# Routed part of a fused attention and mixture-of-experts kernel: first loads behind the row pads, output row numbers spread over three blocks, GpSimd's root ahead of its scatters

## The chip, the cores and the metric

The kernel runs on one core of one Trainium2 chip. Its time is the device time of one execution in microseconds (us). The median of the runs of the kernel before is the number to compare with. One further execution was taken with the hardware profiler; all rows below are from it.

## What is computed

For x of 8 sequences by 256 tokens by 512 features, and a context of the same shape:

```
x = x + attention(layernorm(x), context)      # scores cut to the 54 largest of 256, softmax, times context, times W_o
h = layernorm(x)
scores = softmax(h @ gate_w.T)                # 16 experts
topk_w, topk_ids = top_k(scores, 6)           # weights divided by their sum
out = sum over the 6 chosen experts e of w_e * (silu(g) * u) @ w2_e.T,   [g, u] = h @ w13_e.T
out = out + the same unit with the shared weights (two shared halves here)
x = x + out
```

Each expert has an inner width of 352. All matrix products are made of three products of rounded high and low parts (fp32r), which keeps fp32 accuracy.

## The kernel before, in words

**Work and its order.** 2048 tokens are 16 tiles of 128. A first stage runs over 8 batches of two tiles in a software pipeline written out by hand (`iteration(i)` on every engine): attention of batch i, the residual and second layernorm of batch i-1, router and shared unit of batch i-2, and for batch i-3 the places in the sorted buffer. Then the block stage: blocks 0 to 7 (`FIRST` = 8) are shared-unit blocks for the last four batches, blocks 8 and on are routed blocks of 128 rows that belong to one expert each, and 16 more blocks use the second half of the shared weights. For each block TensorE runs, in this order, `block_transpose(n + 1)` (L749), `hidden_transpose(n - 1)` (L771), `gate_up(n)` (L761, 24 matmuls of 352 columns) and `down(n - 1)` (L784, 9 matmuls of 512 columns). ScalarE makes the high parts (L935) and silu (L1025); VectorE makes the low parts (`tokens_lo`, `hidden_lo`, L1164), the hidden product (L1457, L1460), and takes the result (L1466 for a shared block, L1472 for a routed one).

**Sorted rows.** `scatter(b, t)` on GpSimd (L1683) writes the 128 rows of a tile six times, once for each chosen expert, to rows of `sorted_dram` that `idx` names. Eight batches give 96 such indirect DMAs. `sorted_dram` has a region for each expert; behind the last used row of each the sync engine writes 128 rows of zeros, the pads (L539, 16 of them, one for each expert, and one spare at L541). The first routed block may be loaded (`load_sorted`, L554) when all scatters and all pads have landed.

**Output rows.** `rows_y` holds for each token and choice the row of `y_dram` from which the last stage gathers results (L1802). It is worked out on VectorE at L1593 to L1600 in two halves of four steps, in the middle of the shared blocks, between block 5 and block 6.

**Weight sets.** `slots` has three places for split weights. Set 0 is the first shared half, set 1 expert 0, set 2 expert 1, and so on. Raw weights pass through the single buffer `raw`. Set 1 is split in four pieces by ScalarE and VectorE (`next_hi_piece`, `next_lo_piece`), set 2 and all later ones by GpSimd (`split_into`, L1758 and L1760). TensorE waits on `w_ready` for the set of a block. The raw weights of set 2 are loaded by the sync engine (L543 and L500) behind the pads.

**Roots.** The inverse standard deviation of both layernorms is a power of -0.5 on GpSimd (`root1`, `root2`, L1663 and L1665). ScalarE's `ln1_apply` (L953) waits for it, and it is the last step of ScalarE's iteration, so all that ScalarE does for the next iteration is queued behind it. In the iterations i = 3 and i = 4 GpSimd has `root1(i + 3)` between the two halves of `scatter(i - 3, .)`.

**A wait between batches of scatters.** At its start `scatter(b, 0)` waits until all twelve scatters of batch b-1 have landed:

```
if within(b - 1):
    pool.wait_ge(scattered[(b - 1) % XN2S], ((b - 1) // XN2S + 1) * (16 * TPB * TOPK))
```

The functions that the change touches:

## Time and profile before

| | us |
|---|---|
| median of 3 runs | 1206.38 (1205.79 to 1210.7) |
| the profiled execution, its own time | 1203.98 |
| its span, first to last instruction | 1202.2 |
| TensorE matmuls busy | 1119.6 (93% of the span) |
| VectorE / ScalarE / GpSimd busy | 562.2 / 320.9 / 577.1 |

How to read it: the first stage lasts until about 300 us, the shared blocks until about 355, the routed blocks until about 1083, the last 16 shared blocks until the end. TensorE is busy nearly everywhere, so that time is to be had only where it stands still, and where its granted clock is at the lower of its two levels (a clock of 0.50 in the rows is 1.2 GHz, 1.00 is 2.4 GHz). In a row of a timeline the bracket at its end tells how long the engine was idle just before it and what ended that.

### The profile page before, as it was taken

The numbers are of one execution on the slowest core, as the hardware profiler recorded it, in microseconds if no ns is written. First come the engines' busy times: TensorE is split into PE (matmuls) and PEld (weight loads), VectorE is DVE, ScalarE is ACT, GpSimd is POOL, SyncE is SP. The second block draws the span as 40 slices with busy tenths as digits, with TensorE's granted clock in tenths as the row PEclk, the third lists the DMA queues.
The fourth block names the chain that finished last, engine by engine and source line by source line (L and its number), as shares of the span: only waits on it lengthen the run. The fifth ranks groups of instructions, "written<-read, shape, count | busy, mean of one in ns | idle before, by whom it ended". The sixth has DMA issues, their size and how long they took to land.

```text
span 1202.2 us, 24627 instructions
## 1 busy us (share of the span) xinstructions
PE 1119.6 (93%) x6782; PEld 1042.7 (87%) x6783; DVE 562.2 (47%) x1442; ACT 320.9 (27%) x597; POOL 577.1 (48%) x368
## 2 busy tenths in 40 slices
PE   4679989977976999999999999999999999999998
PEld 4579988966966999999999999999999999999997
DVE  5668767785572434343434343434343434333332
ACT  4424545421421222222222222222222222122221
POOL 3542256456665454055044054143489888764400
PEclk9889998978987999999999999999999999999999
DMA  8345478684795442444242442442487977987821
GB/s 299 126 155 191 159 286 299 253 307 163 282 330 188 143 161 73 159 147 157 77 154 78 153 152 80 152 152 80 152 214 195 251 202 165 213 184 152 187 81 50
DMA packets 91208, 210.36 MB, mean 175 GB/s; under 512 B 10416, under 2 KB 10416, under 8 KB 88608
## 3 DMA queue, kind: packets, MB, share of 16 engines
q0 software_dynamic: 27024, 83.57, 25.2%
q1 hardware_dynamic: 48880, 98.51, 24.3%
q10 hardware_dynamic: 15264, 27.79, 6.3%
q8 instruction: 19, 0.31, 0.1%
q14 instruction: 21, 0.17, 0.0%
HBM read 113.76 MB, written 96.08 MB: 175 GB/s over the span
## 4 chain that ended last, share of the span: by engine, by line
PE 68%; POOL 2%; DMA 2%; issue 1%; DVE 0%; SPq 0%; ACT 0%; DVEq 0%; ACTq 0%; POOLq 0%
PE ps L761 39%; PE ps L784 21%; PE ps L749 5%; PE ps L771 3%; POOL sorted_dram L1683 2%; DMA sorted_dram<-xn_all,idx 1%; DMA acc<-y_dram,rows_y 0%; DMA y_dram<-arena 0%; DMA arena<-sorted_dram 0%; DVE tail L1164 0%; DVE acc L1466 0%; DVE arena L1472 0%; ACT tail L935 0%; SPq L546 0%; ACTq L1029 0%
## 5 line engine op out<-in xcount | busy, mean ns | idle before, releaser
L761 PE MATMUL ps<-slots,tail 128*128 (+1 forms) x3120 | 533.6, 326 | 0.0
L761 PEld LDWEIGHTS ps<-slots,tail 128*128 128x128 f32 x3120 | 499.5, 189 | 0.0
L784 PE MATMUL ps<-slots,tail 128*128 (+1 forms) x1170 | 290.5, 393 | 6.2 <-DVE tail L1164 6.2
L784 PEld LDWEIGHTS ps<-slots,tail 128*128 128x128 f32 x1170 | 216.8, 189 | 44.6 <-DVE tail L1164 6.8
L935 ACT ACTIVATE tail<-ps 128x512 fp32r<-128x512 f32 (+2 forms) x276 | 140.7, 558 | 301.2 <-PE ps L749 277.1
L1758 POOL CAST slots<-raw 128x4352 fp32r<-128x4352 f32 x16 | 62.9, 3934 | 307.6 <-PE ps L784 293.3
L1164 DVE TENSOR_TENSOR tail<-ps,tail 128x512 fp32r<-128x512 f32 (+2 forms) x276 | 165.7, 639 | 76.4 <-ACT tail L935 76.1
L1460 DVE SCALAR_TENSOR_TENSOR arena<-arena,weight,ps 128x352 f32<-128x352 f32 x106 | 61.5, 580 | 268.7 <-ACT arena L1025 268.7
L1802 POOL DMA_INDIRECT acc<-y_dram,rows_y x96 | 148.8, 1550 | 52.8 <-issue 30.6
L1025 ACT ACTIVATE arena<-ps 128x352 f32<-128x352 f32 x130 | 60.3, 464 | 412.2 <-PE ps L761 412.2
L1760 POOL TENSOR_TENSOR slots<-raw,slots 128x4352 fp32r<-128x4352 f32 x16 | 153.4, 9589 | 1.4
L1472 DVE COPY arena<-ps 128x512 f32<-128x512 f32 x106 | 73.4, 692 | 104.9 <-PE ps L784 104.9
L1683 POOL DMA_INDIRECT sorted_dram<-xn_all,idx x72 | 73.5, 1020 | 45.2 <-issue 27.1
L749 PEld LDWEIGHTS ps<-ident,arena 128*128 128x128 f32 x520 | 63.5, 139 | 33.0 <-DMA arena<-sorted_dram 12.3
L749 PE MATMUL ps<-ident,arena 128*128 128x128 f32 x520 | 78.6, 274 | 13.8 <-DMA arena<-sorted_dram 11.6
L631 PE MATMUL ps<-slots 128*128 128x256 f32 x384 | 53.4, 302 | 12.3 <-DVE slots L1164 12.3
L771 PE MATMUL ps<-ident,arena 128*128 128x128 f32 x390 | 64.2, 274 | 0.3 <-DVE arena L1457 0.3
L631 PEld LDWEIGHTS ps<-slots 128*128 128x128 f32 x384 | 51.8, 210 | 13.7 <-DVE slots L1164 10.4
L669 PE MATMUL ps<-slots,tail 128*128 128x512 f32 x192 | 48.9, 413 | 9.2 <-DVE tail L1164 6.8
L669 PEld LDWEIGHTS ps<-slots,tail 128*128 128x128 f32 x192 | 37.8, 200 | 18.4 <-DVE tail L1164 7.7
L653 PE MATMUL ps<-tail,slots 128*128 128x256 f32 x192 | 34.3, 353 | 16.8 <-DVE tail L1164 16.8
L653 PEld LDWEIGHTS ps<-tail,slots 128*128 128x128 f32 x192 | 32.7, 261 | 19.5 <-DVE tail L1164 19.4
(169 smaller groups left out, 847.8 us busy)
## 6 DMA issues: line engine op xcount, KB each, us to landing
y_dram<-zeros SPq DMA_DIRECT2D x14, 2048.0 KB, 13.7
arena<-sorted_dram SPq DMA_DIRECT2D x106, 264.0 KB, 2.7
y_dram<-arena ACTq DMA_DIRECT2D x106, 256.0 KB
raw<-w POOLq DMA_DIRECT2D x14, 1408.0 KB
raw<-w POOLq DMA_DIRECT2D x28, 256.0 KB
arena<-xn_dram SPq DMA_DIRECT2D x24, 256.0 KB, 3.4
sorted_dram<-zeros SPq DMA_DIRECT2D x17, 264.0 KB, 3.1
acc<-x SPq DMA_DIRECT2D x8, 512.0 KB, 8.8
```

What stands on the lines that cost most here:

```text
L631: mm = pe.matmul(ps_qo[:, j, :], w, a, start=n == 0, stop=n == len(prods) - 1)
L669: mm = pe.matmul(ps_proj[t], o, w, start=n == 0, stop=n == len(prods) - 1)
L749: mm = pe.transpose(ps_bx[:, c, :], xb[j][:, c * P:(c + 1) * P], ident[:, :])
L761: mm = pe.matmul(bank, a[:, c, :], slots[:, bass.ds(off + at, INNER)], start=c == 0 and part == 0 and w == 0, stop=c == KC - 1 and part == 1)
L771: mm = pe.transpose(ps_ht[:, c, :], hid[:, c * P:(c + 1) * P], ident[:, :])
L784: mm = pe.matmul(ps_y[j % 2], a[:, c, :], slots[:, bass.ds(off + at, D)], start=c == 0 and part == 0 and w == 0, stop=c == HC - 1 and part ...
L935: act.activation(dst, src, ACT.Copy).then_inc(done, 1)
L1164: dve.tensor_tensor(dst, src, f32(high), ALU.subtract).then_inc(done, 1)
L1472: dve.tensor_copy(ys[j % 2], ps_y[j % 2]).then_inc(y_taken, 1)
L1683: pool.indirect_dma_start(sorted_dram[:, :], bass.IndirectOffsetOnAxis(idx[:, 2 * b + t, k:k + 1], 0), rows_out[b % XN2S][:, t, :], None). ...
L1760: pool.tensor_tensor(slots[:, at + WSET:at + SLOT], raw[:, :], f32(slots[:, at:at + WSET]), ALU.subtract)\
L1802: pool.indirect_dma_start(acc[:, t, :], None, y_dram[:, :], bass.IndirectOffsetOnAxis(rows_y[:, t, k:k + 1], 0), compute_op=ALU.add)\
```

## The change

1. The sync engine issues the first two loads of sorted rows right behind the 16 pads; the raw weights of set 2 and the spare pad come behind these loads. The spare pad has a semaphore of its own, waited for ahead of the spare routed blocks.
2. The eight steps of the output row numbers leave their place behind shared block 5. They run in three portions (2, 3 and 3 steps) in the routed blocks 8, 9 and 10, behind the step that takes the result of the block before (7, 8 and 9). GpSimd waits for both halves before it splits set 2 (the third split).
3. On GpSimd `root1` goes ahead of both halves of `scatter`, and the wait of a batch's scatters for those of the batch before is gone.

```diff
+ROW_PARTS = 0, 2, 5, 8, 8
...
             for e in range(EXPERTS):
                 row = sp.value_load(pad_tab[0:1, e:e + 1], min_val=e * REGION, max_val=e * REGION + TOKENS)
                 sp.dma_start(sorted_dram[bass.ds(row, P), :], zeros).then_inc(padded, 16)
-            for m in range(1, UNROLL):
-                sp.dma_start(sorted_dram[bass.ds(row + m * P, P), :], zeros).then_inc(padded, 16)
-            sp.wait_ge(w_ready, 1 + READY)
-            sp.dma_start(raw[:, 0:W13], w13_v[:, 1, :]).then_inc(set2_in, 16)
-            load_down(raw[:, W13:WSET], w2_v, 1, set2_in)
...
             sp.wait_ge(tables_ready, 1)
-            sp.wait_ge(padded, 16 * (EXPERTS + UNROLL - 1))
+            sp.wait_ge(padded, 16 * EXPERTS)
...
                 for j in range(UNROLL):
                     load_sorted(g * UNROLL + j, j, first=True)
+            sp.wait_ge(w_ready, 1 + READY)
+            sp.dma_start(raw[:, 0:W13], w13_v[:, 1, :]).then_inc(set2_in, 16)
+            load_down(raw[:, W13:WSET], w2_v, 1, set2_in)
+            for m in range(1, UNROLL):
+                sp.dma_start(sorted_dram[bass.ds(row + m * P, P), :], zeros).then_inc(spare_padded, 16)
...
+            sp.wait_ge(spare_padded, 16 * (UNROLL - 1))
             used = load_used(sp)
...
-            for half in range(2):
-                part = idx[:, half * half_t:(half + 1) * half_t, :].rearrange("p t k -> p (t k)")
...
             for n in range(6, FIRST):
                 front(n, n % UNROLL)
...
+            def output_rows(half, part):
...
                     take_y(n - 1, (j - 1) % UNROLL, None if j < 3 else 16)
+                for part in range(*ROW_PARTS[j:j + 2]):
+                    output_rows(part // 4, part % 4)
...
                 if t == 0:
                     pool.wait_ge(idx_ready, b + 1)
-                    if within(b - 1):
-                        pool.wait_ge(scattered[(b - 1) % XN2S], ((b - 1) // XN2S + 1) * (16 * TPB * TOPK))
...
-                if i == -2:
+                if within(i + 3) and i != -1:
                     root1(i + 3)
                 if within(i - 3):
                     scatter(i - 3, 0)
-                if within(i + 3) and i >= 0:
-                    root1(i + 3)
...
                     scatter(b, t)
+            pool.wait_ge(rows_y_ready, 2)
             split_into(2, 2 * SLOT)
```

In the rows of instructions below, line numbers of the kernel before are those of the listing; the changed kernel's own are a few lines higher (its pads are L541, its first loads L551, the steps of the row numbers L1603 to L1610, its roots L1671 and L1673, its scatters L1689, the split L1762). "waits" names the semaphores that an instruction waits for.

The sync engine from the last pad to the second load of sorted rows, before:

```order
L539 DMA sorted_dram<-zeros 128x528
L541 ISA
L541 DMA sorted_dram<-zeros 128x528
L543 DMA raw<-w 128x2816 [waits w_ready]
L500 DMA raw<-w 128x512 x2
L500 DMA raw<-w 96x512
L561 UNCONDITIONAL_BRANCH [waits scattered0,scattered1,y_filled,scattered2,padded,tables_ready]
L546 TENSOR_LOAD row_tab
L546 ISA x2
L554 ISA [waits bx_mm]
L554 DMA arena<-sorted_dram 128x528
```

And now:

```order
L541 DMA sorted_dram<-zeros 128x528
L558 UNCONDITIONAL_BRANCH [waits scattered0,scattered1,y_filled,scattered2,padded,tables_ready]
L543 TENSOR_LOAD row_tab
L543 ISA x2
L551 ISA [waits bx_mm]
L551 DMA arena<-sorted_dram 128x528
```

The loads of raw weights and the spare pad no longer stand between the last pad and the wait; they follow the second load.

GpSimd in iteration i = 4, from the split of a context batch to the next one, before:

```order
L1651 TENSOR_TENSOR slots<-raw,slots 128x1024 [waits ct_split]
L1683 DMA sorted_dram<-xn_all,idx 35072x528 [waits sel_ready,idx_ready,scattered0]
L1683 DMA sorted_dram<-xn_all,idx 35072x528 x5
L1663 TENSOR_TENSOR rstd<-ve,neghalf 128x2 [waits ln1_var,xn_ready]
L1665 TENSOR_TENSOR shift<-negm,rstd 128x2 [waits pool_step]
L1683 DMA sorted_dram<-xn_all,idx 35072x528 x6
L1657 CAST slots<-raw 128x1024 [waits ctx_n_in,o_mm]
```

And now:

```order
L1659 TENSOR_TENSOR slots<-raw,slots 128x1024 [waits ct_split]
L1671 TENSOR_TENSOR rstd<-ve,neghalf 128x2 [waits ln1_var,xn_ready]
L1673 TENSOR_TENSOR shift<-negm,rstd 128x2 [waits pool_step]
L1689 DMA sorted_dram<-xn_all,idx 35072x528 [waits idx_ready,sel_ready]
L1689 DMA sorted_dram<-xn_all,idx 35072x528 x11
L1665 CAST slots<-raw 128x1024 [waits ctx_n_in,o_mm]
```

The root of the first layernorm stands ahead of all twelve scatters, and the first of them has no `scattered` among its waits. The same holds for i = 3, and the wait is gone from the scatters of all batches.

VectorE in the routed blocks 8 and 9 of the changed kernel, from the result of block 7 to that of block 8; before, the same stretch was this without its rows of L1603 and L1606, which stood behind shared block 5:

```order
L1469 TENSOR_TENSOR acc<-ps,acc 128x512 [waits down_mm]
L1603 TENSOR_TENSOR x<-idx,blocks_m 128x720 [waits dve_step]
L1606 TENSOR_TENSOR x<-x,skipped 128x720 [waits dve_step]
L1167 TENSOR_TENSOR tail<-ps,tail 128x512 [waits bx_hi]
L1167 TENSOR_TENSOR tail<-ps,tail 128x384 [waits ht_hi]
L1479 TENSOR_LOAD ready_tab
L1479 ISA x2
L1482 ISA [waits hid_ready,bx_hi]
L1482 COPY weight<-arena 128x1
L1463 SCALAR_TENSOR_TENSOR arena<-arena,weight,ps 128x352 [waits weight_kept,ht_mm,silu_ready]
L1475 COPY arena<-ps 128x512 [waits down_mm]
```

The steps stand between the result of one block and the low parts of the next; the second and third portion stand likewise behind the results of blocks 8 and 9.

## Rows read from the trace of the kernel before

**Rows 1.** Waits of the engines, 290 to 385 us: us in total, times, longest
```profile
PE ps L749 <- DMA arena<-sorted_dram: 11.6, 1, 11.6
...
PE ps L784 <- DVE tail L1164: 4.8, 1, 4.8
```

**Rows 2.** Timeline of TensorE around the start of the routed blocks
```profile
354.80 4.21 PE L784 MATMUL ps<-slots,tail 128*128 128x512 f32 x9 [4.80 <-DVE tail L1164]
370.60 1.12 PE L749 MATMUL ps<-ident,arena 128*128 128x128 f32 x4 [11.59 <-DMA arena<-sorted_dram]
```

**Rows 3.** Chain that ended last, in order of time: start us, us, what
```profile
358.77 8.17 DMA sorted_dram<-xn_all,idx
...
367.89 2.67 DMA arena<-sorted_dram
```

**Rows 4.** Timeline of GpSimd, first scatters of batches 6 and 7, and two long ones
```profile
322.45 0.96 POOL L1683 DMA_INDIRECT sorted_dram<-xn_all,idx  x1 [3.67 <-issue]
...
341.58 0.96 POOL L1683 DMA_INDIRECT sorted_dram<-xn_all,idx  x1 [3.95 <-issue]
...
347.30 1.67 POOL L1683 DMA_INDIRECT sorted_dram<-xn_all,idx  x1 [0.30 <-issue]
...
350.54 1.87 POOL L1683 DMA_INDIRECT sorted_dram<-xn_all,idx  x1 [0.30 <-issue]
```

**Rows 5.** Timeline of the sync engine: all 16 pads, and the last one alone
```profile
332.84 21.60 SPq L539 DMA_DIRECT2D sorted_dram<-zeros  x16
...
354.11 0.33 SPq L539 DMA_DIRECT2D sorted_dram<-zeros  x1
```

**Rows 6.** Line L539, the pads: from issue to landing
```profile
DMA to landing us min/median/max: 2.6/3.0/3.5
```

**Rows 7.** Line L1683, 337 to 360 us, the last 13 scatters: issue to landing
```profile
DMA to landing us min/median/max: 3.8/4.3/9.6
```

**Rows 8.** Windows: busy of PE, PEld, DVE, ACT, POOL; PEclk, DMA share, GB/s
```profile
333.00:337.00 4.00, 4.00 (x23) 3.53 (x22) 2.87 (x14) 1.35 (x2) 3.09 (x4) 1.00 0.95 366
```

**Rows 9.** Timeline of VectorE: first half of the output row numbers
```profile
346.69 1.44 DVE L1593 TENSOR_TENSOR x<-idx,blocks_m 128x720 f32<-128x720 int32 x1
348.16 0.91 DVE L1596 TENSOR_TENSOR x<-x,skipped 128x720 f32<-128x720 f32 x1
349.10 0.90 DVE L1598 TENSOR_REDUCE x<-x 128x48 f32<-128x720 f32 x1
350.04 0.21 DVE L1600 TENSOR_TENSOR rows_y<-idx,x 128x48 int32<-128x48 int32 x1
```

**Rows 10.** Timeline of VectorE: variance of batch 6's first layernorm
```profile
147.84 0.15 DVE L1177 TENSOR_SCALAR ve<-mv 128x2 f32<-128x2 f32 x1
```

**Rows 11.** Timeline of ScalarE: layernorm applied, batches 6 and 7
```profile
160.81 1.52 ACT L953 ACTIVATE arena<-acc,shift,rstd 128x512 f32<-128x512 f32 x2 [2.81 <-POOL shift L1665]
...
197.78 1.52 ACT L953 ACTIVATE arena<-acc,shift,rstd 128x512 f32<-128x512 f32 x2 [2.43 <-POOL shift L1665]
```

**Rows 12.** Timeline of TensorE: attention times context, in iterations 4 and 5
```profile
163.59 3.13 PE L653 MATMUL ps<-tail,slots 128*128 128x256 f32 x24 [3.27 <-DVE tail L1164]
...
200.56 5.49 PE L653 MATMUL ps<-tail,slots 128*128 128x256 f32 x24 [2.88 <-DVE tail L1164]
```

**Rows 13.** Windows, columns as in rows 8
```profile
200.00:204.00 4.00, 3.44 (x16) 3.45 (x17) 4.00 (x15) 3.44 (x7) 3.03 (x4) 0.50 1.04 410
```

**Rows 14.** Timeline of VectorE: low parts for routed blocks 10 and 8
```profile
386.73 1.16 DVE L1164 TENSOR_TENSOR tail<-ps,tail 128x512 fp32r<-128x512 f32 x2 [0.38 <-ACT tail L935]
```

**Rows 15.** Timeline of TensorE: `down` of block 8, first `gate_up` of expert 1
```profile
390.07 2.22 PE L784 MATMUL ps<-slots,tail 128*128 x9
...
419.45 4.09 PE L761 MATMUL ps<-slots,tail 128*128 x24
```

**Rows 16.** Timeline of GpSimd: split of set 2
```profile
367.96 3.81 POOL L1758 CAST slots<-raw 128x4352 fp32r<-128x4352 f32 x1 [8.23 <-DMA raw<-w]
371.86 9.56 POOL L1760 TENSOR_TENSOR slots<-raw,slots 128x4352 fp32r<-128x4352 f32 x1
```

29 lines of the change are left out of this document (16 added, 13 removed).

## The prediction, written before the changed kernel ran

> **What bounds the kernel now.** I read the waits first, then TensorE's timeline at the longest of them, the chain that ended last, the timelines of the engines that feed it, and last the first stage, where the root is moved. TensorE is the bound behind 370 us; what the change can win is where it stands still ahead of that. The longest wait of all is for the first load of sorted rows, 11.6 us, and just ahead of it `down(5)` waits 4.8 us for VectorE [rows 1]. So TensorE does one `down` (4.21 us) in the 16.4 us of waits that end at 370.60 [rows 2]. The chain says what the load waits for: the last scatter is issued at 358.77 and needs 8.17 us to land (366.94); the sync engine then needs 0.95 us to the load's issue at 367.89, and the load 2.67 us [rows 3]. The 4.8 us for VectorE are the row numbers' time, but they lie inside the wait for the scatters: without them TensorE would only wait longer for the load.
>
> **First loads, scatters and pads.** Three things let the last scatter go earlier.
> - The wait for the batch before is gone. It held the first scatter of batch 6 for 3.67 us and that of batch 7 for 3.95 us [rows 4]; the trace puts both to "issue", but the usual gap is 0.30, and both stand at a change of batch, as the code has it. 3.37 + 3.65 = 7.0 us.
> - Two scatters took 1.67 and 1.87 us instead of 0.96 [rows 4], beside the first step of each half of the row numbers (1.44 us, at 346.69 for the first half; the second half begins behind its last step at 350.04 [rows 9]). With these steps gone: 0.71 + 0.91 = 1.6 us.
> - The raw weights of set 2 no longer travel beside the last scatters. The last 13 scatters landed in 3.8 to 9.6 us, median 4.3 [rows 7]; I take the median for the last one.
>
> The last scatter is then issued at 358.77 - 8.6 = 350.2. Scatters (264 KB each, one in 1.26 us, 214 GB/s) and pads (264 KB, one in (354.11 - 332.84)/15 = 1.42 us, 191 GB/s [rows 5]) together ask for 405 GB/s while the window with both moved 366 at a DMA share of 0.95 [rows 8]. Over the 17.4 us that they now run together the queues fall behind by 39 x 17.4 = 0.68 MB, 1.9 us. So the last scatter lands at about 350.2 + 4.3 + 1.9 = 356.4. The pads alone then leave 175 GB/s free, which takes the remainder away in 3.9 us, by 354.1.
>
> **The pads become the last wait.** The sync engine's pads are not moved: the last one is issued at 354.11 [rows 5] and takes 3.0 us (2.6 to 3.5) [rows 6]: 357.1. From there 0.95 us of the sync engine, 0.1 for the waits that it now passes later, 2.67 for the load: TensorE starts at 360.85 instead of 370.60. **Gain 9.75 us.** The bounds: if the last scatter still needed 8.17 us and 1.9 of backlog, 360.3 + 3.7 = 364.0, a gain of 6.6; if the pad took 2.6, 10.15. The value is near the upper end because the 8.17 belongs to the one scatter that shared the DMA engines with 2.2 MB of weights. TensorE still stands still for 8.7 us and restarts at the lower clock, as before: `down(5)`, after only 4.80 us of idling, took 4.21 us [rows 2] against 2.22 at the full clock [rows 15]. I count no change there.
>
> On the long scatters I weigh a rule. The rows show that a scatter beside the first step, a `tensor_tensor` with two inputs in SBUF, lasts until 0.84 us after that step (346.69 + 1.44 + 0.84 = 348.97 = 347.30 + 1.67) [rows 4, 9]. The Trainium skill (SBUF, Who interferes with whom) says otherwise: such an instruction contends only with GpSimd's reads, and the writing of descriptors needs the write side. By that page the 1.6 us would stay, the last scatter would land at 358.0, behind the pads, and the gain would be 8.85 instead of 9.75.
>
> **The root ahead of the scatters.** The variance of batch 6 is ready at 147.99 [rows 10], yet ScalarE applies the layernorm at 160.81, after 2.81 us of waiting for GpSimd, and for batch 7 at 197.78 after 2.43 us [rows 11]. GpSimd stood at its first scatter, waiting for `idx`, with the root queued behind six scatters. Queued behind `ln1_apply` on ScalarE is the high part of the probabilities, for which VectorE waits and then TensorE: idle 3.27 us at 163.59 and 2.88 us at 200.56 [rows 12]. Both are longer than ScalarE's waits, so all of these come back: **2.81 + 2.43 = 5.2 us**, with 0.5 us of idling left each time. Bounds: 0, if another input of VectorE is just as late, and 6.1, all of the idling. The rest of the stage hangs on this loop of ScalarE, VectorE and TensorE, so it moves forward as a whole, the scatters of batches 5 to 7 with it, and the 9.75 add to it. What is late next is TensorE itself.
>
> **The clock behind the second of these waits.** At 200.56 the 24 matmuls take 5.49 us, at 163.59 the same 24 take 3.13 [rows 12]; the granted clock is 0.50 in 200 to 204 us [rows 13], the lower level (1.2 GHz), after 2.88 us of idling. With only 0.5 us of idling ahead the clock should stay up: **2.4 us**. Bounds: 2.4, or -3 if a later gap, which kept its clock before, now loses it. The Trainium skill (TensorE: Matmul & The Clock Gate, What's actually happening) says that the activity window runs free of the program; the trace agrees, as 3.27 us of idling cost no clock and 2.88 did [rows 12]. By that page this term is partly chance.
>
> **What is added.** VectorE's steps in the routed blocks: 1.44 + 0.91 = 2.35 us in block 8, 0.90 + 0.21 + 1.44 = 2.55 in block 9, 0.91 + 0.90 + 0.21 = 2.0 in block 10 [rows 9], little more with the gaps between (2.4, 2.5, 2.0 from start to start). VectorE is free from 386.35 and starts its low parts at 386.73 [rows 14]; with the steps it starts at 388.85 at the latest and ends at 390.0, just when `down` of block 8 starts, at 390.07 [rows 15]. So nothing, or 0.1 us in each of two blocks. I take 0.
>
> The third split, in the old time: the last step ends behind the result of block 9. A block is about 6.66 us (4.09 and 2.22 of matmuls [rows 15], and the transposes). Two blocks after 386.35 is 399.7, plus 2.0: 401.7. The split takes 3.81 + 9.56 us and 0.1 between [rows 16]: set 2 is ready at 415.2. TensorE wants it for the first `gate_up` of expert 1 at 419.45 [rows 15]. Its cover is 4.2 us, and since both ends move with TensorE, the earlier start doesn't change that. Set 3 follows with some 8 us of loading (the wait for set 2's was 8.23 [rows 16]) and 13.5 of splitting, ready at 437, and is wanted one expert, some six blocks or 40 us, behind set 2. Each further set has 40 us of blocks for 22 us of work, so GpSimd catches up. Cost 0. The second load is wanted a block after the first, the raw weights and the spare pad much later.
>
> **The sum.** 9.75 + 5.2 + 2.4 = 17.4 us. The profiled execution took 1203.98, which gives 1186.6; the median of the runs is 2.4 above it, so I predict **1189.0**. About 0.5% (6 us) is what a measurement can tell from no change.
>
> **Rivals.**
> - *The DMA engines hold the start.* Pads and scatters at 405 GB/s against 366 moved: if they land 3 us or more later than I say, or the first load shares its time with the set 2 weights. For it: a share of 0.95 [rows 8] and landings up to 9.6 us [rows 7]. Against it: the weights stand behind the loads now. It gives 6.6 instead of 9.75: 1192. Chance 0.15.
> - *The clock falls elsewhere.* The window of the rule above is shifted against every gap between 200 and 305 us. One more stretch at the lower clock instead of one less: 2.4 + 3 us given back, 1194.5. As well one less again: 1186. Chance 0.15.
> - *The root was not what ScalarE waited for in effect,* because another input is as late. Then neither the 5.2 nor the 2.4 come, 1196.6. Against it: VectorE and TensorE are idle over the whole wait. Chance 0.07.
> - *The third split comes too late, and the kernel is slower.* It now starts behind VectorE's steps, which go at the pace of TensorE's blocks. From 4.2 us of delay on, each us is one at the end; 21.6 us of delay, three blocks, would eat the gain, and four blocks (26.6 us) would give 1211.4. Nothing in the rows makes VectorE three blocks late. Chance 0.02, and with a smaller delay (one block, 1191.5) 0.03.
> - *The change wins at one place only,* as the pads' landing is not shortened by anything it does and moves later. That is the first rival in a stronger form; down to 1198. Chance 0.02.
>
> **Chances.** My forecast, 1186 to 1192: 0.56. The cases above fill the rest. The range that holds 8 in 10 is 1184 to 1195. Faster by over 0.5%: 0.96; within 0.5%: 0.02; slower: 0.02.
>
> **What would show it.** In the new profile: no gap over 0.5 us between scatters of different batches, and the last issued about 8.6 + 7.6 us earlier than 358.77; the first sorted load waiting for pads, not scatters, in the chain; TensorE idle 8 to 9 us ahead of its first routed transposes, which start near 353.3 (360.85 less 7.6). ScalarE's L953 not waiting for GpSimd in batches 6 and 7, and the 24 matmuls near 193 us at 3.1 us. No wait of TensorE for set 2, the split ending about 4 us ahead of it. I am wrong if TensorE waits at expert 1's first block, if the last scatter lands behind the last pad, or if the stage up to 300 us is shorter by less than 5 us.

## The result, and the profile after

| | before | after |
|---|---|---|
| median of 4 runs, us | 1206.09 (1205.77 to 1210.7) | 1189.62 (1189.39 to 1194.95) |
| ratio, 95% interval | | 0.9865 [0.9829, 0.9902] |
| the profiled execution, its own time and span | 1203.98, 1202.2 | 1194.95, 1193.3 |
| TensorE / VectorE / ScalarE / GpSimd busy | 1119.6 / 562.2 / 320.9 / 577.1 | 1117.2 / 560.6 / 320.4 / 575.1 |

The changed kernel is 16.5 us faster, where 17.4 had been forecast; in a repeat on another chip (a1 below) it was 13.5. The profiled execution of before was 2.1 us below its median and that of after is the slowest of its four, so the two spans differ by 8.9 us only. Single executions of one kernel differ by up to 5.6 us in this table, so a step has to be judged in its own stretch and, where it is small, over several profiles.

**The restart of TensorE.** The chain that ended last, in order of time (start us, us, what), of the changed kernel; between the rows left out stand the sync engine's steps:

```profile
351.49 2.07 DMA sorted_dram<-zeros
...
354.41 2.72 DMA arena<-sorted_dram
357.17 1.11 PE ps L752 x4
```

The timeline of its sync engine:

```profile
329.19 22.63 SPq L541 DMA_DIRECT2D sorted_dram<-zeros  x16
354.41 1.49 SPq L551 DMA_DIRECT2D arena<-sorted_dram  x2
356.14 0.34 SPq L562 DMA_DIRECT2D raw<-w  x1
...
358.26 0.40 SPq L565 DMA_DIRECT2D sorted_dram<-zeros  x1
```

And the timeline of its GpSimd: one of the three long scatters (and the VectorE instruction beside it), the last scatter, and the third split:

```profile
326.80 1.29 DVE L1499 TENSOR_TENSOR slots<-raw,slots 128x1088 fp32r<-128x1088 f32 x1 [0.48 <-ACT slots L938]
326.96 1.97 POOL L1689 DMA_INDIRECT sorted_dram<-xn_all,idx  x1 [0.31 <-issue]
...
344.99 0.96 POOL L1689 DMA_INDIRECT sorted_dram<-xn_all,idx  x1 [0.31 <-issue]
...
390.28 3.83 POOL L1762 CAST slots<-raw 128x4352 fp32r<-128x4352 f32 x1 [44.33 <-DVE rows_y L1610]
394.19 9.56 POOL L1764 TENSOR_TENSOR slots<-raw,slots 128x4352 fp32r<-128x4352 f32 x1
```

The last 16 scatters, from issue to landing, where [rows 7] had 4.3 and up to 9.6:

```profile
DMA to landing us min/median/max: 3.8/4.8/5.1
```

In [rows 3] the load waited for the last scatter. Now the last scatter is issued at 344.99, lands within 5.1 us, and the load waits for the last pad, 351.49 + 2.07 = 353.56. The raw weights stand behind the two loads. Between the batches no wait for landings is left; the first scatter of batch 6, at 314.22, waits 1.23 us for `idx`, where I had said that no such gap would be over 0.5.

TensorE around the restart, where [rows 2] had 4.80 and 11.59 us of waiting, and the first routed blocks:

```profile
346.25 2.21 PE L787 MATMUL ps<-slots,tail 128*128 128x512 f32 x9
357.17 1.11 PE L752 MATMUL ps<-ident,arena 128*128 128x128 f32 x4 [8.71 <-DMA arena<-sorted_dram]
...
358.58 5.43 PE L764 MATMUL ps<-slots,tail 128*128 128x352 f32 x24
...
377.16 2.21 PE L787 MATMUL ps<-slots,tail 128*128 x9
380.53 0.63 PE L752 MATMUL ps<-ident,arena 128*128 128x128 f32 x4 [1.16 <-issue]
...
391.84 2.21 PE L787 MATMUL ps<-slots,tail 128*128 x9
394.88 0.63 PE L752 MATMUL ps<-ident,arena 128*128 128x128 f32 x4 [0.84 <-issue]
...
408.91 4.09 PE L764 MATMUL ps<-slots,tail 128*128 x24
```

Two things are to be seen. `down(5)` (the product with the second weights for block 5), now at 346.25, waits for nothing and runs at the full clock, so the whole idle time is in one piece of 8.71 us and TensorE restarts at the lower clock: 24 matmuls of `gate_up` in 5.43 us instead of 4.09. And behind `down(8)` and `down(10)`, where the passes of blocks 9 and 11 end, TensorE stands still for 1.16 and 0.84 us, which no row of before shows. The last row is the first `gate_up` of expert 1, 5.2 us behind the end of the third split (394.19 + 9.56 = 403.75); it waits for nothing.

VectorE ahead of the first of these two stops:

```profile
372.76 0.69 DVE L1469 TENSOR_TENSOR acc<-ps,acc 128x512 f32<-128x512 f32 x1 [0.98 <-PE ps L787]
373.37 1.44 DVE L1603 TENSOR_TENSOR x<-idx,blocks_m 128x720 f32<-128x720 int32 x1
374.84 0.91 DVE L1606 TENSOR_TENSOR x<-x,skipped 128x720 f32<-128x720 f32 x1
375.66 1.15 DVE L1167 TENSOR_TENSOR tail<-ps,tail 128x512 fp32r<-128x512 f32 x2
```

The low parts (L1167) end at 376.81, 0.35 us ahead of `down(8)` at 377.16. That is in time for `down(8)`, and yet the transposes behind it come late.

**The first stage.** TensorE's attention times context (L656) in the iterations 4 and 5, and its projection (L672) in iteration 6, of the changed kernel; the last row is the load wait of a shared block, which comes up below:

```profile
160.99 3.13 PE L656 MATMUL ps<-tail,slots 128*128 128x256 f32 x24 [0.35 <-DVE tail L1167]
...
195.39 3.13 PE L656 MATMUL ps<-tail,slots 128*128 128x256 f32 x24 [0.35 <-DVE tail L1167]
...
234.73 7.34 PE L672 MATMUL ps<-slots,tail 128*128 128x512 f32 x24 [2.47 <-DVE tail L1167]
...
303.80 1.11 PE L752 MATMUL ps<-ident,arena 128*128 128x128 f32 x4 [1.05 <-DMA arena<-xn_dram]
```

The same projection, and `down(3)`, in the kernel before:

```profile
242.41 5.74 PE L669 MATMUL ps<-slots,tail 128*128 128x512 f32 x24 [2.46 <-DVE tail L1164]
...
335.59 2.31 PE L784 MATMUL ps<-slots,tail 128*128 128x512 f32 x9
```

Of the idle times of 3.27 and 2.88 us in [rows 12] 0.35 is left each time, and the second group of 24 is back at 3.13 us. The 2.4 us that its clock brought are partly given back one iteration later: after an idle time of the same length (2.47 and 2.46 us) the projection takes 7.34 us instead of 5.74; the granted clock there is 0.65, as the row of that window shows (columns as in [rows 8]):

```profile
234.00:238.00 4.00, 3.27 (x9) 2.55 (x10) 3.56 (x13) 0.00 (x0) 3.61 (x4) 0.65 0.51 191
```

ScalarE's L956 for batch 7 now stands without a wait in its row, where [rows 11] had 2.43 us:

```profile
192.61 1.51 ACT L956 ACTIVATE arena<-acc,shift,rstd 128x512 f32<-128x512 f32 x2
```

### The profile page after: what moved, and what is told of

Read it like the earlier page. It is cut to its first block, busy times and chain, and to the rows that moved or that the text cites. A ratio compares the mean times of both kernels' runs of the same rounds, so it can differ in the third digit from the quotient of the medians.

```text
span 1193.3 us, 24620 instructions
## 1 busy us (share of the span) xinstructions
PE 1117.2 (94%) x6782; PEld 1039.4 (87%) x6783; DVE 560.6 (47%) x1442; ACT 320.4 (27%) x597; POOL 575.1 (48%) x368
## 4 chain that ended last, share of the span: by engine, by line
PE 86%; DVE 3%; issue 3%; DMA 3%; SPq 2%; POOL 2%; ACT 1%; DVEq 0%; ACTq 0%; POOLq 0%
PE ps L764 40%; PE ps L787 22%; PE ps L752 5%; PE ps L672 4%; PE ps L634 4%; PE ps L774 3%; PE ps L711 3%; PE ps L656 2%; PE ps L604 2%; SPq L540 1%; POOL sorted_dram L1689 1%; PE ps L695 1%; DVE tail L1167 1%; DMA arena<-xn_dram 1%; PE ps L737 1%
## 5 line engine op out<-in xcount | busy, mean ns | idle before, releaser
L1762 POOL CAST slots<-raw 128x4352 fp32r<-128x4352 f32 x16 | 63.0, 3935 | 310.9 <-PE ps L787 245.2
L1167 DVE TENSOR_TENSOR tail<-ps,tail 128x512 fp32r<-128x512 f32 (+2 forms) x276 | 165.6, 639 | 69.2 <-ACT tail L938 68.9
L1807 POOL DMA_INDIRECT acc<-y_dram,rows_y x96 | 148.9, 1551 | 54.2 <-issue 30.9
L752 PEld LDWEIGHTS ps<-ident,arena 128*128 128x128 f32 x520 | 63.5, 140 | 35.1 <-issue 10.1
L752 PE MATMUL ps<-ident,arena 128*128 128x128 f32 x520 | 79.2, 275 | 15.1 <-DMA arena<-sorted_dram 8.7
L1689 POOL DMA_INDIRECT sorted_dram<-xn_all,idx x72 | 71.5, 992 | 37.0 <-issue 20.1
L672 PE MATMUL ps<-slots,tail 128*128 128x512 f32 x192 | 50.6, 424 | 9.2 <-DVE tail L1167 6.8
L672 PEld LDWEIGHTS ps<-slots,tail 128*128 128x128 f32 x192 | 38.9, 206 | 19.1 <-DVE tail L1167 8.0
L774 PEld LDWEIGHTS ps<-ident,arena 128*128 128x128 f32 x390 | 47.0, 142 | 2.0 <-DVE arena L1460 1.8
L656 PE MATMUL ps<-tail,slots 128*128 128x256 f32 x192 | 31.1, 330 | 11.4 <-DVE tail L1167 11.4
## 6 DMA issues: line engine op xcount, KB each, us to landing
y_dram<-zeros SPq DMA_DIRECT2D x14, 2048.0 KB, 13.5
```

The lines of the kernel that those rows point to most:

```text
L672: mm = pe.matmul(ps_proj[t], o, w, start=n == 0, stop=n == len(prods) - 1)
L752: mm = pe.transpose(ps_bx[:, c, :], xb[j][:, c * P:(c + 1) * P], ident[:, :])
L774: mm = pe.transpose(ps_ht[:, c, :], hid[:, c * P:(c + 1) * P], ident[:, :])
L1167: dve.tensor_tensor(dst, src, f32(high), ALU.subtract).then_inc(done, 1)
L1689: pool.indirect_dma_start(sorted_dram[:, :], bass.IndirectOffsetOnAxis(idx[:, 2 * b + t, k:k + 1], 0), rows_out[b % XN2S][:, t, :], None). ...
L1807: pool.indirect_dma_start(acc[:, t, :], None, y_dram[:, :], bass.IndirectOffsetOnAxis(rows_y[:, t, k:k + 1], 0), compute_op=ALU.add)\
```

## Three stretches, by which all kernels are compared

The span varies by several us with what happens ahead of 160 us, which the change doesn't touch. So I cut TensorE's time at three marks. **A** runs from the end of the work ahead of iteration 4's attention times context to the start of `down(3)` (before: 335.59 - (163.59 - 3.27) = 175.27): mainly the root's part. **B** runs from there to the restart (370.60 - 335.59 = 35.01): loads, scatters, pads. **C** runs from the restart to the end of the span (1202.2 - 370.6 = 831.6): the row numbers in the routed blocks, the third split, and the clock of the restart. One profile stands behind each row; the times and ratios are those of the timed runs, against the kernel before on the same chip.

| kernel | root ahead | row numbers | A | B | C | time, us | ratio |
|---|---|---|---|---|---|---|---|
| before | no | at block 5 | 175.3 | 35.0 | 831.6 | 1206.1 | 1 |
| after | yes | routed blocks | 171.3 | 25.2 | 836.1 | 1189.6 | 0.9865 |
| a1 after, again | yes | routed blocks | 169.6 | 26.0 | 834.5 | 1192.0 | 0.9882 |
| a2 no batch wait | no | at block 5 | 178.4 | 30.9 | 832.8 | 1202.4 | 0.9970 |
| a3 loads only | no | at block 5 | 176.4 | 29.7 | 834.1 | 1201.4 | 0.9958 |
| a4 root only | yes | at block 5 | 168.7 | 36.6 | 835.5 | 1198.9 | 0.9927 |
| b1 rows in the gap | yes | ahead of `front(7)` | 168.8 | 25.7 | 832.8 | 1187.6 | 0.9842 |
| b2 rows back | yes | at block 5 | 171.2 | 24.9 | 832.0 | 1189.7 | 0.9847 |
| b3 pads early | yes | routed blocks | 169.0 | 23.2 | 835.3 | 1187.7 | 0.9830 |
| b4 no root | no | routed blocks | 176.3 | 26.0 | 835.5 | 1199.8 | 0.9938 |
| c1 pads early, rows back | yes | at block 5 | 168.8 | 23.9 | 832.0 | 1186.6 | 0.9852 |
| c2 pads early, gap | yes | ahead of `front(7)` | 168.8 | 23.8 | 832.9 | 1188.4 | 0.9861 |
| c3 batch wait back | yes | routed blocks | 168.6 | 27.7 | 835.6 | 1192.4 | 0.9887 |
| c4 split not held | yes | routed blocks | 169.2 | 25.1 | 851.2 | 1206.8 | 0.9995 |

A is 175.3 to 178.4 in the four kernels without the root's move (mean 176.6) and 168.6 to 171.3 in the ten with it (mean 169.4): **7.2 us**, for which I had forecast 5.2 + 2.4 = 7.6. In the changed kernel's own profile A is only 4.0 us shorter than in that of before. Cut once more, at the router's matmuls (L695, 293.48 us in the changed kernel, L692 at 299.12 before), the first part is 138.8 to 142.2 us without the root's move and 132.0 to 133.1 with it, 7.8 us apart in the mean. The second part, up to `down(3)`, is 36.1 to 36.9 us in twelve kernels, but 38.5 in the changed kernel's profile and 38.2 in b2's. There TensorE waited 1.52 us for VectorE's hidden product and then 1.05 us (0.64 in b2) for the rows of a shared block, the row of 303.80 above. These 2 us are no effect of the change: a1 is the same kernel and has 36.5.

C is 834.5 to 836.1 in the five kernels whose row numbers are in the routed blocks behind a held split, and 831.6 to 834.1 in seven of the eight others, with a4 (835.5) as the exception: **2.8 us** between the means of the five and of the seven (835.4 and 832.6), 2.5 with a4 counted. Some 0.4 of it, by an estimate from the rows of `gate_up`, is the restart of b2 and c1 at the full clock (4.10 us instead of 5.43), told below.

## The experiments

**a1, the changed kernel again,** with no edit.

> The changed kernel once more, five rounds. Its own theory (the pads end the wait; the terms 5.2, 2.4 and 9.8 us): 1188 to 1190 us, 16 to 17.5 below the kernel before; the restart of TensorE behind its long wait at 353 to 354 us if the shared blocks keep the 7.6 us of the first stage, at 357 if about 4 us are given back again between 295 and 305 us. The rival (that the 4 us given back there are fixed, since the first stage's gain meets a load that lands no earlier) says 357 in this profile too, and a total gain of at most 13.5 us in the profile.

Measured: 1192.03 us (1190.59 to 1193.8), ratio 0.9882 [0.9863, 0.9900]. The gain is 13.5 us. The restart, the two stops behind `down(8)` and `down(10)` (1.13 and 0.84 us) and the pads (16 in 23.22 us) are there again. The projection that took 7.34 us took 5.74 here, and the second one behind it, at 286.53, 7.32 instead of 5.78. The rival's number came for the restart (357.38), but not its reason: nothing is given back ahead of `down(3)` here (36.5 us from the router's matmuls, as before); this execution was 1.2 us later than the other at the first mark, and its B is 0.7 longer.

**a2, the kernel before without the batch wait alone.**

```diff
-                    if within(b - 1):
-                        pool.wait_ge(scattered[(b - 1) % XN2S], ((b - 1) // XN2S + 1) * (16 * TPB * TOPK))
```

> The kernel before with nothing changed but the wait of a batch's scatters for those of the batch before, which is gone. My theory: the last scatter is issued 7 us earlier, at about 351.8, ahead of the weights of set 2, so it lands in about 5 us; the spare pad (issued 354.65, 3.8 to land) then ends the wait at 358.5, and the first load follows at 359.5: 8 us less than before, 1198. The rival (the row numbers and the weights beside the last scatters matter as much as the wait) says 5 us or less, 1201.

Measured: 1202.36 us, 0.9970 [0.9956, 0.9985]: 3.2 us, and B shorter by 4.1. The forecast of 8 us was too high, and the rival, 5 us or less, was nearer. The chain in front of the restart shows where the rest went; the first row is VectorE's last low part of set 1, the second the issue of the raw weights, the third the first load of sorted rows:

```profile
355.45 1.21 DVE slots L1496
356.68 0.41 SPq L543
...
359.90 6.84 DMA arena<-sorted_dram
```

The scatters were done in time, but the sync engine may issue the weights only when set 1 is split (`w_ready`), and VectorE ends that behind the row numbers, at 356.66. It then issued 2.2 MB of weights until 358.9, and the load, at 359.90, landed in 6.84 us instead of 2.67 [rows 3]. The wait was in the way, but alone its removal only hands the stop to the order of the loads.

**a3, the kernel before with the sync engine's new order alone** (its part of the change, except that the spare pad stands ahead of the raw weights here, not behind them; both are behind the first two loads).

> The kernel before with only the sync engine's order changed: first loads behind the 16 pads, then the weights of set 2 and the spare pad. My theory: the scatters are issued as before, the last at 358.8, but land in 4 to 5 us instead of 8.2, so the restart comes 3 to 4 us earlier: 1202 to 1203. The rival (DMA queues hold the start, the weights are no burden) says no change: 1206.

Measured: 1201.36 us, 0.9958 [0.9942, 0.9974]: 4.2 us, and B shorter by 5.3. The end of the wait, in the chain:

```profile
358.59 2.73 DMA sorted_dram<-xn_all,idx
...
362.26 2.74 DMA arena<-sorted_dram
```

The last scatter, issued at nearly the same time as before, lands in 2.73 us instead of 8.17 [rows 3]. So the 8.17 was the weights' doing, as I had taken it.

**a4, the kernel before with the root's move alone.**

```diff
-                if i == -2:
+                if within(i + 3) and i != -1:
                     root1(i + 3)
                 if within(i - 3):
                     scatter(i - 3, 0)
-                if within(i + 3) and i >= 0:
-                    root1(i + 3)
```

> The kernel before with only the root of the first layernorm ahead of the scatters. My theory: 5.2 us of waiting and 2.4 us of lower clock come back by 210 us, and all of it reaches the end, 1198 to 1199. The rival (part is given back between 295 and 305 us, where a load of a shared block behind the weights of set 1 holds TensorE) says 3.5 to 4 us in the end, 1202.

Measured: 1198.91 us (1193.82 to 1202.99), 0.9927 [0.9901, 0.9953]: 6.6 us. A is 6.5 shorter than before's. B is 1.6 longer, as the two batch waits are 4.39 and 4.58 us here, 1.3 more together than in [rows 4]: part of the lead is given back where the scatters wait for their own landing. The stretch that the rival named, between the router's matmuls and `down(3)`, is 36.7 us against 36.5 before, so nothing is lost there.

**b1, the row numbers in VectorE's idle time ahead of shared block 7,** with no steps in the routed blocks.

```diff
             for n in range(6, FIRST):
+                if n == 7:
+                    for part in range(8):
+                        output_rows(part // 4, part % 4)
                 front(n, n % UNROLL)
...
-                for part in range(*ROW_PARTS[j:j + 2]):
-                    output_rows(part // 4, part % 4)
```

> The changed kernel, with the eight steps of the output row numbers moved once more: behind the result of shared block 5, ahead of VectorE's low parts for routed block 8, where VectorE stood idle for 9.9 us. My theory of the stalls behind blocks 9 and 11 (VectorE's steps delay ht_lo, and TensorE's sequencer has the loop's branch and table reads behind that down): both stalls, 1.3 and 1.0 us, go, and the restart stays where it was, so 2.4 us less than the changed kernel's 1192.0: 1189.6. The rival (these stalls are instruction fetch or chance, like those near 1000 us) says they stay, 1192.

Measured: 1187.58 us, 0.9842 [0.9815, 0.9869]. TensorE's timeline at the restart and behind `down(8)` and `down(10)`:

```profile
351.44 1.11 PE L752 MATMUL ps<-ident,arena 128*128 128x128 f32 x4 [9.26 <-DMA arena<-sorted_dram]
...
371.98 2.22 PE L787 MATMUL ps<-slots,tail 128*128 x9
374.04 0.60 PE L752 MATMUL ps<-ident,arena 128*128 128x128 f32 x4
...
385.30 2.22 PE L787 MATMUL ps<-slots,tail 128*128 x9
387.36 0.60 PE L752 MATMUL ps<-ident,arena 128*128 128x128 f32 x4
```

No stop is left: the transposes stand 2.06 us behind the start of `down`, against 3.37 and 3.04 in the changed kernel (380.53 - 377.16, 394.88 - 391.84). So the steps in the routed blocks cause both stops, 1.31 + 0.98 = 2.3 us. The trace shows it plainly; the ratio is 0.0040 below a1's, but the two intervals overlap, so the runs alone would not prove it.

**b2, the changed kernel with the row numbers back at shared block 5,** in one piece of eight steps.

> The changed kernel with the row numbers back at their old place, between shared blocks 5 and 6. If the pads end the wait, as the chain of the changed kernel says, the scatters have some 4 us to spare: the last one is issued 1.6 us later, TensorE restarts where it did, and with no steps in the routed blocks the time is 2.4 us less than the changed kernel's: 1189.6. The rival (the steps' removal from the scatters is what made the first load early) says 1.6 us more on the start, and 1191 or above.

Measured: 1189.69 us, 0.9847 [0.9820, 0.9875]. TensorE ahead of the restart:

```profile
350.70 3.84 PE L787 MATMUL ps<-slots,tail 128*128 128x512 f32 x9 [4.79 <-DVE tail L1167]
356.43 0.66 PE L752 MATMUL ps<-ident,arena 128*128 128x128 f32 x4 [1.89 <-DMA arena<-sorted_dram]
...
357.17 4.10 PE L764 MATMUL ps<-slots,tail 128*128 128x352 f32 x24
```

`down` waits 4.79 us for VectorE again, and the restart is not later for it: B is 24.9, against 25.2 and 26.0. And TensorE restarts at the full clock: 4.10 us for the 24 matmuls instead of 5.43. `down` cuts the idle time in two here, and only 1.89 us are left behind it; it runs at the lower clock itself (3.84 us instead of 2.21), but into a wait. The cut alone is not enough: in before, a2 and a3 `down` cuts the idle time too, 11.59, 7.50 and 6.22 us are left, and the same 24 matmuls take 4.91 to 5.81 us. One scatter took 1.65 us again. Taking the row numbers out of the shared blocks has thus bought nothing at the restart: they lay in the shadow of the pads. That holds with the new order of the loads; in a2, with the old one, they were on the chain.

**b3, pads earlier:** the load of shared block 7 goes behind the sixth pad instead of ahead of the first.

```diff
-            for n in range(4, FIRST):
+            for n in range(4, FIRST - 1):
                 load_block(n, xn2_v, INSIDE * TPB + n, n % UNROLL)
             sp.wait_ge(pads_ready, 1)
             for e in range(EXPERTS):
+                if e == 6:
+                    load_block(FIRST - 1, xn2_v, INSIDE * TPB + FIRST - 1, (FIRST - 1) % UNROLL)
```

> The changed kernel with the load of shared block 7 moved from ahead of the pads to behind the sixth pad, so that the pads start about 5 us earlier. If the pads end the wait, TensorE restarts earlier until the scatters end it: the last scatter of the changed kernel's profile is issued at 345.0 and takes 4.8 us, 349.8 against the pads' 353.6, so 3 to 4 us less, 1188.5; DMA load may add to the scatters' landing. The rival (the DMA engines bound both, not the sync engine's issue) says at most 1 us less, 1191.

Measured: 1187.74 us (1186.24 to 1188.2), 0.9830 [0.9804, 0.9857]. B is 23.2, 2.0 shorter than after's and 2.8 shorter than a1's. The pads end the wait of the changed kernel, and whatever brings them forward brings the restart forward, until the scatters are last again: with the pads and the row numbers moved (c1) the chain has a scatter of 5.21 us in front of the load.

**b4, the changed kernel with the root where it was** (the reverse of a4's diff).

> The changed kernel with the root of the first layernorm back between the halves of the scatters. My theory: ScalarE waits again for 2.8 and 2.4 us, TensorE is idle over 2.8 us twice and loses its clock in one of the two or both; 6 to 8 us more than the changed kernel, 1198 to 1200. The rival (much of the root's gain is lost again to lower clock behind other gaps) says 3.5 to 4.5 us, 1196.

Measured: 1199.79 us, 0.9938 [0.9918, 0.9959], 7.6 us below before, against 13.5 to 16.5 with the root. Both stops of [rows 12] are back, 3.25 and 2.88 us, with 4.48 and 5.49 us for the 24 matmuls behind them, and A is 176.3. The root's move is worth 6 to 9 us by the medians, 7.2 by A, and adds to the rest.

**c1 and c2, pads early together with b2's and with b1's place of the row numbers.**

> The changed kernel with the load of shared block 7 behind the sixth pad (as in the run before) and with the row numbers back between shared blocks 5 and 6. If what the two showed apart adds up: the first load some 2.5 us earlier (the pads), no stalls behind blocks 9 and 11 (2.4 us), and TensorE back at the full clock at once, since the delay of down(5) splits its idling in two (1.4 us): 1186 minus nothing for the scatters, or 1185 to 1186 beside 1189.7 for the changed kernel with the rows back alone. The rival (the row numbers now lie on the scatters, which end the wait) says 1.5 us more, 1187.

> As the one before, but with the row numbers in VectorE's idle time behind shared block 5's result. The idle time is 7.9 us there now and the steps take 6.9, so nothing waits for them; TensorE restarts at the lower clock: 1 to 1.5 us above the other, about 1185 to 1187 beside 1187.6 for the changed kernel with the steps there alone. The rival (the steps' end delays VectorE's low parts for block 8) says 1188.

Measured: c1 1186.57 us (1183.91 to 1189.73), 0.9852 [0.9828, 0.9876]; c2 1188.42, 0.9861 [0.9841, 0.9880]. TensorE in c1:

```profile
345.62 4.21 PE L789 MATMUL ps<-slots,tail 128*128 128x512 f32 x9 [4.80 <-DVE tail L1169]
350.29 0.95 PE L754 MATMUL ps<-ident,arena 128*128 128x128 f32 x4 [0.45 <-DMA arena<-sorted_dram]
...
351.32 4.10 PE L766 MATMUL ps<-slots,tail 128*128 128x352 f32 x24
```

In c1 TensorE waits only 0.45 us behind `down`, and the restart is at the full clock. In c2 it waits 7.29 us and restarts at the lower one (5.41 us), as said; the first `gate_up` starts 1.40 us behind the transposes there, against 1.41 in b1, so the rival's delay of the low parts does not show. c1 has the lowest median of all and b3 the lowest ratio; the intervals of b1, b2, b3, c1 and c2 overlap, so there is no order among them that the runs show.

**c3, the changed kernel with the batch wait back.**

> The changed kernel with the wait of a batch's scatters for those of the batch before put back. The last scatter is issued 6.5 to 7 us later, near 351.7, and lands in about 3 us since the pads are then past: 354.8 to 356 against the pads' 353.6. So 1 to 3 us more than the changed kernel's 1192, 1193 to 1195. The rival (the wait was worth its whole 7 us) says 1199.

Measured: 1192.41 us, 0.9887 [0.9866, 0.9909]. GpSimd waits 3.76 and 3.86 us at the two changes of batch, the last scatter ends the wait for the load, and B is 27.7. By the ratio it can't be told from the changed kernel (a1, 0.9882); only the stretch shows the cost. By B the batch wait costs 1.7 to 2.4 us in the finished kernel, where it cost 4.1 when removed alone (a2): the pads take over.

**c4, the changed kernel without GpSimd's wait for the row numbers** ahead of the third split.

```diff
-            pool.wait_ge(rows_y_ready, 2)
             split_into(2, 2 * SLOT)
```

> The changed kernel without GpSimd's wait for the row numbers ahead of the third split. The wait's own cost is nothing by my sum (set 2 ready 4 us ahead of TensorE's need); the split then runs beside VectorE's steps of two inputs, each of which may wait for a part of the split or hold it. If they collide, VectorE's low parts come late and TensorE stalls for some us: 1192 or more. If nothing collides: the same, 1192. The rival (the late split costs time somewhere) says less than 1190.

Measured: 1206.75 us (1202.05 to 1208.83), 0.9995 [0.9976, 1.0014]. **Without this one line the gain is gone.** GpSimd:

```profile
365.64 9.54 POOL L1764 TENSOR_TENSOR slots<-raw,slots 128x4352 fp32r<-128x4352 f32 x1
...
384.37 3.85 POOL L1762 CAST slots<-raw 128x4352 fp32r<-128x4352 f32 x1 [6.62 <-issue]
388.30 10.49 POOL L1764 TENSOR_TENSOR slots<-raw,slots 128x4352 fp32r<-128x4352 f32 x1
```

VectorE at the same time:

```profile
369.80 6.61 DVE L1603 TENSOR_TENSOR x<-idx,blocks_m 128x720 f32<-128x720 int32 x1
...
377.26 1.15 DVE L1167 TENSOR_TENSOR tail<-ps,tail 128x512 fp32r<-128x512 f32 x2
...
384.45 4.98 DVE L1603 TENSOR_TENSOR x<-idx,blocks_m 128x720 f32<-128x720 int32 x1
389.36 1.14 DVE L1167 TENSOR_TENSOR tail<-ps,tail 128x512 fp32r<-128x512 f32 x2
...
395.58 3.97 DVE L1606 TENSOR_TENSOR x<-x,skipped 128x720 f32<-128x720 f32 x1
```

And TensorE:

```profile
378.55 4.20 PE L787 MATMUL ps<-slots,tail 128*128 x9 [4.79 <-DVE tail L1167]
...
390.74 4.20 PE L787 MATMUL ps<-slots,tail 128*128 x9 [3.33 <-DVE tail L1167]
```

The step L1603, 1.44 us by itself, started beside GpSimd's `TENSOR_TENSOR` and ended at 376.41, 1.23 us behind the end of that (375.18). The next, at 384.45, started beside the cast and ended at 389.43, 1.21 us behind the cast's end (388.22). L1606 at 395.58 ended at 399.55, 0.76 us behind 398.79. So VectorE's instruction seems to have stood still until GpSimd's was done, rather than to have run slower: what was left behind that end is nearly its whole time alone (1.2 of 1.44, 0.76 of 0.91). Of the two splits, the one that met the end of a step and the start of another took 10.49 us instead of 9.54. The Trainium skill (SBUF, Who interferes with whom) states just this pair: a VectorE instruction with two inputs in SBUF contends with a GpSimd instruction that reads SBUF. The rows agree, with 5.2, 3.5 and 3.1 us of standing still (against 1.44, 1.44 and 0.91 alone), and L1167 at 389.36, whose first input is in PSUM, took 1.14 us beside the second split, no more than without it (1.15 at 377.26). C grew by 15.1 us against after: from one `down` to the next it took 11.6, 12.2, 11.2 and 8.2 us instead of 6.7, 8.0, 6.7 and 7.7, together 14.2 of them, partly standing still and partly at the lower clock behind it.

## Why the prediction held, and where it did not

**Loads, scatters and pads (9.75 us): right, in mechanism and in size.** B shrank by 9.8 us (9.1 in a1). The pads end the wait, the last scatter lands earlier than they do, the idle time is 8.71 us where I had said 8.7, and the restart is at the lower clock. Within it small misses cancel. In the time of before (3.65 us are to be added: `down(3)` starts at 335.59 there and at 331.94 here) the last pad was issued at 355.1 instead of 354.1, as 16 pads took 22.63 us instead of 21.60 beside the scatters; and it landed in 2.07 us instead of 3.0. The last scatter was issued 10.1 us earlier (344.99 + 3.65 = 348.6 against 358.77), where I had said 8.6. The backlog of the DMA queues that I had worked out shows nowhere: no scatter near the end took over 5.1 us.

**The long scatters (1.6 us within that): the hold is real, the size did not matter.** The two beside the row numbers are gone, and three others are long, beside the low parts of the next set's weights (L1499, also a `tensor_tensor` with two inputs in SBUF). The one at 326.96 ended at 328.93, which is 0.84 us behind the end of L1499 (326.80 + 1.29), the same 0.84 as in [rows 4, 9]; those at 334.30 and 342.27 likewise. I had overlooked that before had three of this kind as well, of 1.27, 1.62 and 1.98 us at 331.31, 345.38 and 355.24, beside its L1496. In all profiles it is only an instruction that already runs when the issue begins that holds it: the 84 issues behind 305 us in which one began more than 0.12 us into the issue took 0.96 us. The Trainium skill (SBUF, Who interferes with whom) takes it, by inference, that such an instruction leaves the writing of descriptors alone. The rows show the issue held all the same. Whether the writing is held, or GpSimd's reading of `idx` ahead of it, they don't tell apart. And b2 shows that the time was worth nothing, since the scatters were no longer last.

**The root (5.2 us) and the clock behind it (2.4 us): right in mechanism, and within 0.4 us in size over all profiles, which is partly luck:** 7.2 in A for 7.6, 7.8 up to the router's matmuls. By the rows that part is 5.4 us of idling, 1.3 of clock at iteration 4, 2.1 at iteration 5 and -0.9 at iteration 6, 7.9 together, all as differences of the means without and with the move. The clock terms ahead of and behind the one that I had were missing from my sum. The clock term came in full at iteration 5, in all ten profiles, and 1.3 to 1.6 us of it were given back at the projection of iteration 6 in nine of them (7.06 to 7.34 us instead of 5.74), all but a1. (Without the root's move it was lost there in a2 alone, 7.37 us.) This is the rival "the clock falls elsewhere", at half the 3 us that I had priced it at. Against it, the 3.13 us at iteration 4 in the profile of before was the short end of what it can be: in a2, a3 and b4 the same 24 matmuls behind the same 3.26 us of idling took 5.49, 4.51 and 4.48. One profile can't price a clock term; the two errors had opposite signs. In the two profiles of the result both went against the change. The rule that I weighed there, of the Trainium skill (TensorE: Matmul & The Clock Gate, What's actually happening), says that the chip's window of activity runs free of the program; the rows are in accord with that, as 2.5 us of idling in the same place of the same kernel were followed by 7.34 us (after) and 5.74 us (a1).

**The added steps (0 us): wrong.** This is the step that failed: "with the steps it starts at 388.85 at the latest and ends at 390.0, just when `down` of block 8 starts", "I take 0". They cost 2.3 us in TensorE's rows, in both profiles of the changed kernel, and 2.5 to 2.8 in C; b1 shows the stops gone. I had asked whether VectorE is done when `down` starts; it is, by 0.35 us. But the engine's sequencer, which takes the instructions in order and holds the waits, is ahead of that. The order of its work in the loop of two blocks, cut from the kernel:

```python
def group(g, start=0, static=None):
    before = static if static is not None else slot_of(g * UNROLL - 1)
    for j in range(start, UNROLL):
        ...
            here = slot_of(n)
            sets = sets_of(n)
        block_transpose(n + 1, (j + 1) % UNROLL)
        hidden_transpose(n - 1)
        ...
        gate_up(n, j, here)
        down(n - 1, j - 1, before)
```

`down` waits for `ht_lo`, the low parts. Only then can its nine matmuls be issued. At the end of a pass the loop's branch and three table reads follow (`slot_of` twice, `sets_of`), in the middle of a pass two, and then the transposes. From the end of the low parts to the first transposes it took 380.53 - 376.81 = 3.72 us and, the second time, 394.88 - 391.19 = 3.69; in a1, b3, b4 and c3 it was 3.68 to 3.73, each time. In before the low parts were ready 2.2 us ahead of `down` (387.89 against 390.07), which with `down`'s own 2.05 us is enough to hide 3.7. For `down(9)`, in the middle of the loop, they were ready 1.6 us ahead (383.57 against 385.18), just enough, and nothing was lost. That the sequencer's lead is what counts is borne out by these equal leads and by b1; whether the branch, the table reads or the issue of the nine matmuls takes the most of it was not measured, nor whether the lead would be shorter in the middle of the loop.

**The third split (0 us): right.** Ready 5.2 us ahead of expert 1's first block, where I had 4.2. What the prediction does not see is why GpSimd is made to wait for the row numbers at all. I costed the wait and found it harmless; c4 shows that it is the step that makes the spread affordable: without it the kernel is where it was before. The rival in which the third split makes the kernel slower had the right pair of engines and the wrong direction.

**The sum.** By mean stretches 7.2 + 9.4 - 2.8 = 13.8 us; the timed runs gave 16.5 and 13.5. That the first measurement fell 0.6 us from the forecast is thus part luck: 2.8 us of cost that I had at nothing lie within what chips and executions differ by. Of what I had said would show it, two more things came out otherwise. The first routed transposes started at 357.17, not near 353.3, as the first stage had gained 3.65 us instead of 7.6 by `down(3)` in that profile. And the last scatter was issued 13.8 us earlier than in before, not 16.2. I had called myself wrong if the stage up to 300 us were shorter by less than 5; it was by 5.6.

**What stays open.** Why the clock falls behind one idle time of 2.5 us and not behind another of the same length: it went either way in the same kernel (after 7.34, a1 5.74 us). The stops of up to 1.7 us that TensorE shows between 900 and 1100 us under "issue", 2.1 us in sum in before, 2.9 in after, 1.6 in a1, 1.2 in b1: they vary from execution to execution, and I have no experiment on them. C is 835.5 in a4, 3.9 us above before's: these stops account for 2.0 of it (4.1 us in sum) and the 24 matmuls of the restart for 0.7 (5.63 us against 4.91); the rest I have not followed.

## What to carry to other kernels

Several waits that end at nearly the same time are worth the difference to the next one, not their length: the order of the loads alone gave 4.2 us, the batch wait alone 3.2, and the row numbers' move nothing (b2), because the pads stand close behind the scatters; so find the wait that is second to last before costing an edit. When work is put into a loop's slack, measure the slack to where the sequencer of the waiting engine must have its semaphore, not to the start of the waiting instruction: here 3.7 us ahead of the next loop's first matmul. Keep two-input VectorE instructions on SBUF apart from GpSimd's long ones by a wait, and put small vector work where the waiting engine is idle anyway, cutting its idle time in two if the second part is short enough to keep its clock (1.89 us in b2, 0.45 in c1; not 6.22 in a3).

## What the runs showed of the hardware beyond what was expected

- A VectorE `tensor_tensor` of 1.44 us with both inputs in SBUF lasted 6.61 us beside a GpSimd `tensor_tensor`, and 4.98 beside a GpSimd cast; both ended 1.2 us behind GpSimd's instruction (c4).
- An indirect DMA's issue on GpSimd that begins while such a VectorE instruction runs ends 0.84 us behind it, after up to 2.1 us instead of 0.96, in every kernel here (326.80 + 1.29 + 0.84 = 326.96 + 1.97). One that begins more than 0.12 us into the issue does not hold it.
- A load of 264 KB took 2.7 us by itself and 6.84 beside 2.2 MB of weights issued just ahead of it (a2); an indirect DMA of the same size 2.73 and 8.17 (a3, [rows 3]).
- 8.7 us of idling in one piece left the clock at its lower level (gate_up 5.43 us); 4.79 and 1.89 us, with 3.84 us of matmuls between, did not (4.10 us, b2); 4.79 and 6.22, with 4.21 between, did (5.81 us, a3).
- From the semaphore that lets `down` be issued to the first matmul of the next pass of the loop TensorE took 3.68 to 3.73 us, in ten passes of five kernels.
